# One reduction over three chunks in place of three, for the largest |p| of a row tile

## The edit

The reductions of chunks 0, 1 and 2 become one of 1,536 columns, taken just ahead of the product of chunk 3. `pm` has two columns for a tile in place of four.

```diff
-        pm = [sb(f"pm{b}", [TK, NT, 4]) for b in range(STREAMS)]
+        pm = [sb(f"pm{b}", [TK, NT, 2]) for b in range(STREAMS)]
...
-            def largest_p(b, j, c):
-                dve.wait_ge(p_dve[b], 4 * j + c + 1)
-                link(V.tensor_reduce(pm[b][:, j, c:c + 1], pbuf[b][j][:, c * D:(c + 1) * D], AX, ALU.max, apply_absolute_value=True))
+            def largest_p(b, j, lo, hi):
+                dve.wait_ge(p_dve[b], 4 * j + hi)
+                link(V.tensor_reduce(pm[b][:, j, lo // 3:lo // 3 + 1], pbuf[b][j][:, lo * D:hi * D], AX, ALU.max, apply_absolute_value=True))
 
             def gate_times_up(b, j, c):
                 take(g_act[b])
                 v = pbuf[b][j][:, c * D:(c + 1) * D]
                 n = OWN[b][2 * (c % 2)]
-                if c > 0:
-                    largest_p(b, j, c - 1)
+                if c == 3:
+                    largest_p(b, j, 0, 3)
                 take(u_ps[b])
                 V.scalar_tensor_tensor(v, bank[n + 1][0:TK, :], cB[b][:, 3, j:j + 1], v, ALU.mult, ALU.mult).then_inc(p_dve[b], 1)
 
             def quantise_scale(b, j):
-                largest_p(b, j, 3)
+                largest_p(b, j, 3, 4)
                 after()
-                then(V.tensor_reduce(pc[b][:, 0, j:j + 1], pm[b][:, j, :], AX, ALU.max))
+                then(V.tensor_reduce(pc[b][:, 0, j:j + 1], pm[b][:, j, 0:2], AX, ALU.max))
```

## The computation

```python
def rmsnorm(x):
    return x * jax.lax.rsqrt(jnp.mean(x * x, axis=-1, keepdims=True) + EPS)

def activation_quant(x):
    scale = 127.0 / jnp.clip(jnp.max(jnp.abs(x), axis=-1, keepdims=True), 1e-05, None)
    return jnp.clip(jnp.round(x * scale), -128, 127) / scale

def bitlinear(x, w):
    xn = rmsnorm(x)
    xq = ste(xn, activation_quant(xn))
    wq = ste(w, weight_quant(w))
    return jnp.einsum('bsd,hd->bsh', xq, wq)
gate = jax.nn.silu(bitlinear(x, w_gate))
up = bitlinear(x, w_up)
return bitlinear(gate * up, w_down)
```

## Where the time went without the edit

| what | value |
|---|---|
| median of 3 runs | 362.07 us (361.83 to 363.34) |
| the profiled execution: time, span of the slowest core | 363.35 us, 361.5 us |
| PE busy | 286.9 us (79%) |
| DVE busy, instructions | 241.4 us (67%), 451 |
| ACT busy | 237.3 us (66%) |
| POOL busy | 179.3 us (50%) |
| chain that ended last: PE, DVE, ACT, POOL | 37%, 10%, 6%, 3% of the span |
| the same chain: `DVE pm L1180` | 1% of the span |

### Profiler output for the unedited kernel

The page is one execution under the profiler, slowest core; times in us unless marked ns, Lnnn a source line. Parts: engine busy times, 40 slices in busy tenths (PEclk is TensorE's granted clock), DMA queues, the critical chain, the costliest instruction groups (busy, mean ns, idle before and its releaser), DMA issues.

```text
span 361.5 us, 4395 instructions; the slowest of 8 cores (357.7 to 361.5 us)
## 1 busy us (share of the span) xinstructions
PE 286.9 (79%) x1472; PEld 195.5 (54%) x1472; DVE 241.4 (67%) x451; ACT 237.3 (66%) x395; POOL 179.3 (50%) x228
## 2 busy tenths in 40 slices
PE   6989854682884563697668489999989999999994
PEld 6464433542663452464545454676567486567762
DVE  2313878899999999999999986484873143542011
ACT  1262699997889999899998968765645042134420
POOL 2000069994888688256967403617605762142231
PEclk9989995996796558599999699999999999999999
DMA  8998046662122899300000462000000000001002
GB/s 198 282 349 265 0 123 226 234 232 71 46 60 57 265 334 350 93 0 0 0 2 1 150 209 109 0 2 0 2 2 0 2 0 0 2 0 58 1 0 62
DMA packets 6895, 34.21 MB, mean 95 GB/s; under 512 B 1062, under 2 KB 1594, under 8 KB 4054
## 3 DMA queue, kind: packets, MB, share of 16 engines
q1 hardware_dynamic: 6870, 33.90, 29.3%
HBM read 32.84 MB, written 1.06 MB: 94 GB/s over the span
## 4 chain that ended last, share of the span: by engine, by line
PE 37%; DVE 10%; ACT 6%; issue 3%; POOL 3%; DVEq 0%; POOLq 0%
PE bank L750 8%; PE bank L727 8%; PE bank L675 6%; PE bank L628 4%; PE bank L688 4%; PE bank L708 3%; DVE sbuf L1135 2%; DVE sbuf L1128 2%; ACT L787 1%; POOL sbuf L1359 1%; PE bank L660 1%; PE bank L649 1%; PE bank L697 1%; DVE pm L1180 1%; ACT tbuf L901 1%
## 5 line engine op out<-in xcount | busy, mean ns | idle before, releaser
L1359 POOL TENSOR_TENSOR sbuf<-s1buf,sbuf 128x500 f32<-128x500 f32 x32 | 42.6, 1359 | 16.6 <-PE bank L600 16.3
L563 PE MATMUL bank<-bc,pick 96*128 96x250 bf16 x72 | 15.9, 313 | 31.5 <-DVE sbuf L1128 21.2
L600 PE MATMUL bank<-ident,sbuf 128*125 128x128 f32 x224 | 36.3, 317 | 2.4 <-DVE sbuf L1128 2.2
L1359 POOL TENSOR_TENSOR sbuf<-sbuf 128x500 f32<-128x500 f32 x24 | 35.0, 1482 | 4.9 <-PE bank L600 3.6
L1135 DVE TENSOR_TENSOR_SCAN sbuf<-bank,sbuf 128x1000 f32<-128x1000 f32 x16 | 35.8, 2235 | 2.1 <-ACT bank L884 1.6
L600 PEld LDWEIGHTS bank<-ident,sbuf 128*125 128x125 f32 x224 | 33.6, 228 | 5.3 <-DVE sbuf L1128 2.9
L1128 DVE TENSOR_TENSOR sbuf<-sbuf,bank 128x1000 f32<-128x1000 f32 x28 | 32.8, 1171 | 0.0
L563 PEld LDWEIGHTS bank<-bc,pick 96*128 96x128 bf16 x72 | 5.6, 104 | 39.9 <-DVE sbuf L1128 25.4
L961 ACT ACTIVATE tbuf<-tbuf 128x500 f32<-128x500 int16 x8 | 5.0, 620 | 32.1 <-POOL tbuf L1426 32.0
L1340 POOL TENSOR_SCALAR tbuf<-ident,rinv 128x128 f32<-128x128 f32 x4 | 3.4, 840 | 42.7 <-DVE rinv L1087 42.7
L1426 POOL TENSOR_TENSOR tbuf<-tbuf 128x500 f16<-128x500 f32 x8 | 9.1, 1134 | 22.7 <-DVE tbuf L1274 21.7
(11 more groups left out here) (285 smaller groups left out, 800.7 us busy)
## 6 DMA issues: line engine op xcount, KB each, us to landing
stage<-w_t SPq DMA_DIRECT2D x8, 1024.0 KB, 7.7
stage<-gate_t SPq DMA_DIRECT2D x4, 1024.0 KB, 16.7
stage<-down_t SPq DMA_DIRECT2D x3, 1024.0 KB, 6.2
win<-w_in SPq DMA_DIRECT2D x1, 3072.0 KB, 19.0
sbuf<-b_kept SPq DMA_DIRECT2D x6, 500.0 KB, 7.2
w<-up_t SPq DMA_DIRECT2D x2, 1024.0 KB, 24.7
tbuf<-x SPq DMA_DIRECT2D x3, 448.0 KB
win<-x SPq DMA_DIRECT2D x3, 448.0 KB
```

The lines of the kernel that those rows point to most:

```text
L563: last = mm(bank[n][:, k * SEQ:(k + 1) * SEQ], one_hot, bc[b][:, :], start=True, stop=True)
L600: last = mm(bank[YBANK][0:TK, col0:col0 + P], sx[b][slot + cc][:, k * SEQ + j * TK:k * SEQ + (j + 1) * TK], ident[:, :], is_transpose=True ...
L1359: G.tensor_tensor(sx[b][step % SLOTS].rearrange("p (s n) -> p s n", s=2), dtu[b][:, c, :].unsqueeze(1).to_broadcast([P, 2, SEQ]), bb[:, 2 ...
```

## On the chip

The kernel now needs 0.66% more time.

| | kernel before | changed kernel |
|---|---|---|
| median of 8 runs | 361.88 us (360.96 to 363.34) | 364.36 us (363.02 to 365.98) |
| ratio, 95% interval | | 1.0066 (1.0039 to 1.0094) |
| the profiled execution: time, slowest span | 363.35 us, 361.5 us | 365.88 us, 364.1 us |
| first product of stream 0 to the last scan, cores at full clock | 48.8 to 49.2 us | 50.3 to 50.5 us |
| first product of stream 1 to the last tile's small reduction | 25.9 us | 26.7 us |

The change cost 0.66%, about 2.4 us, where 0.2 us was forecast. The three lower lines are differences of start times in VectorE's timeline, read on every core. The first stretch runs from the first product (L1189) to the last scan (L1135); the second from the first L1189 of stream 1 to the fourth L1194. The two stretches grew by about 1.6 and 0.83 us.

What follows compares the result with a forecast made beforehand. VectorE was taken to bound stream 0, and TensorE stream 1 until the flag, then waits through VectorE's reductions to TensorE's transposes. Minus 0.24 plus 0.45 gave about 0.2 us slower: 362.3 us, range 361.2 to 363.4.

Steps and rivals of the forecast that it cites:

- What the long reduction takes: VectorE, every tile: one reduction of 1,536 elements takes about 1.74 us, against 2.04 us for three of 512.
- VectorE sets the pace of the first stream's stage, so 0.24 us of its work saved is 0.24 us gained: Stream 0, 155 to 184 us: VectorE runs without a gap; 0.12 us saved per tile, about 0.24 us for two.
- The last tile after the flag, 0.45 us on the path: Stream 1's last tile, after the flag tested behind its third chunk: chunk 3's product and TensorE's transposes come 0.45 us later.
- The same delay in stream 1's first tile costs nothing: Stream 1's first tile: the same delay falls beside a busy TensorE and costs nothing.
- The strongest way to be slower, 364.0 us: All four tiles: chunk 3's late product frees a PSUM bank late, stalling TensorE's queue about 0.5 us each; about 364.0 us.

## Review

### Why the prediction was wrong

The forecast was 362.3 us, 0.2 us slower, with a range of 361.2 to 363.4 us; the kernel took 364.36 us, 2.4 us slower by the ratio 1.0066 (1.0039 to 1.0094). The main cause is in the first stream's stage, which grew by 1.6 us on the cores at full clock. The product of chunk 3 comes 0.5 us later behind the long reduction, and ScalarE, which sets the pace from there on, and then TensorE's transposes come 0.5 us later with it. TensorE's idle time ahead of the second transposes grows from 1.37 to 1.97 us, and its granted clock falls from 1.00 to 0.50 for the down projection, which takes 6.59 us for 3.67. VectorE then waits 1.05 us for the row broadcast queued behind it.

- **What the long reduction takes: right.** About 1.74 us was estimated from rows of 512 and 4 elements; it took 1.75 us. The Trainium skill, "VectorE: DVE Perf Modes", section on the TRN2 errata, says that the fixed latency lies between instructions, so that a single large tile pays it once. The trace agrees: three reductions of 0.69 us became one of 1.75 us, and VectorE's busy time fell by 1.1 us.

- **"VectorE sets the pace of the first stream's stage, so 0.24 us of its work saved is 0.24 us gained": wrong, and the step that failed most.** From the first product to the last scan that stage went from 48.8 to 50.4 us on core 1. VectorE had shown no idle time up to 184 us, but it was near others' limits: with two short reductions gone it waited 0.45 us for GpSimd and 0.21 us for ScalarE's silu, which ate the saving. Just behind, in the kernel before, stood an idle 0.40 us that the forecast did not look at, ahead of the scan that needs ScalarE's decays. ScalarE has 0.1 us of idle time in all from the square of chunk 3 to those decays, so it is ScalarE that sets the pace there: the square waits for the product of chunk 3, both come 0.53 us later, and so does that scan, with VectorE idle 0.65 us ahead of it. This later order makes about 0.6 us of the 1.6 us.

- **The clock: not in the forecast at all.** It looked at VectorE's queue and not at what TensorE does in the gap. With six matmuls put into that gap the two cores at full clock kept 1.00, had the down projection back at 3.67 us and took 49.4 and 49.5 us for the stage, where the changed kernel has 50.3 to 50.5 us. That is 0.9 us for a gap filled with useless work. The Trainium skill, "TensorE: Matmul & The Clock Gate", Part 1, says that the gate follows how busy the engine has lately been; the trace agrees, 1.00 with the gap filled and 0.50 with it open, with the same projection behind. The gap's length alone does not decide it. On four cores of the unchanged kernel whose gap was 1.59 to 1.65 us, with a clock of 1.00 ahead of it, two kept 1.00, one lost it in part and one as fully as the changed kernel does (6.62 us). The fall also comes at different moments on cores that otherwise run alike: 25.8 us after the first product on one of those four and 27.8 us on another. On all six cores of the changed kernel it came at 25.5 to 25.9 us, so how often such a core would escape is open.

- **Another TensorE clock, another price.** On cores already at 0.81 ahead of the gap the kernel before takes 49.7 us for the stage (with the first stream as before, 49.3 to 49.8 us in ten cores) and the changed kernel 49.4 to 49.7 us on all but one of ten. VectorE is idle 1.43 us ahead of the scan that needs ScalarE's decays in the kernel before, 0.49 us in the changed one, and the scan starts at the same distance from the first product (30.4 us). The projection, where it takes 5.74 us, delays VectorE by 0.24 us in either kernel, and the change costs the first stream almost nothing. The exception had a projection of 6.73 us, waited 1.24 us and took 50.7 us; with the first stream alone changed three of six such cores did the same (6.65 to 6.73 us, and 50.6 us for the stage).

- **The last tile after the flag, 0.45 us on the path: mechanism right, size half.** It cost 0.83 us: 4.80 us for 3.97 us, and with the second stream alone changed it was 4.80 us too. The term that was mis-sized is the start of the long reduction. It was put right behind the product of chunk 2; but the wait for the silu of chunk 3 stands ahead of it, and that silu came 0.46 us later than the reduction could have begun. With the reduction put ahead of that wait the stretch was 4.37 us, 0.40 us more than before, close to the forecast's 0.45.

- **The same delay in stream 1's first tile costs nothing: right.** From its first product to its last small reduction that tile took 12.1 us for 11.6, and from there to the flag it was 9.9 us for 10.3; the sum is 21.9 us in both.

- **The strongest way to be slower, 364.0 us: right in its size by chance.** It named a stall of TensorE's queue by a late PSUM bank, 0.5 us in each of four tiles. A late bank does show (on core 1 TensorE waits 0.68 us for one in the first stream's second tile), but TensorE's waits for VectorE to free a bank add up to 1.35 us in that stage, for 1.51 us before. What the runs show instead is one wait for a slow projection, one for a silu, and ScalarE's later work. Slower by over 0.5% had been given a chance of 0.08.

The parts for the cores at full clock: 0.9 to 1.0 us by the clock, 0.6 us by the later order in stream 0, 0.83 us after the flag; together about 2.4 us. The share of the later order was taken from the traces and not isolated by a run of its own at full clock.

That this meets the 2.4 us measured is in part luck, because the time is that of the slowest core. In the profiled execution that is a core at 0.81, whose first stage took 49.7 us, 0.9 us more than on the slowest core before, and which began that stage 1.0 us later, ahead of anything that the change touches. The four timed executions of the changed kernel in which no core had so low a mean clock took 363.02 to 364.03 us, 1.1 to 2.2 us over the median before. And where nearly all cores are at 0.81 in both kernels, the medians lie 1.3 us apart. So the two mechanisms are shown, and their sum for a core at full clock, but not that they make up the whole measured difference.

### What to carry to other kernels

Three small operations that each filled a wait are worth less merged than their summed length says: the merged one lands in a single place, and what counts is what stands behind that place. Before crediting a busy engine with time saved, look one step ahead in its inputs (here GpSimd's and ScalarE's) for how soon they could be there, and list the waits ahead of the moved operation that it does not need itself. And when a change makes TensorE's inputs later by half a microsecond, look at the granted clock of the matmuls behind the gap: here 0.6 us more idle time went with 2.9 us more matmul time, and moving the small broadcast ahead of the long projection took away VectorE's wait for it. An engine without idle time in one window is not yet the one that sets the pace: look for the first wait behind the window.

### What the runs showed of the hardware

How the granted clock answered to a gap in TensorE's work (the second gap, 0.77 to 0.85 us, stands between the transposes and the 16 matmuls of the down projection, which take 3.67 us at full clock), on all profiled cores with a clock of 1.00 ahead of the first gap:

| first gap | cores | projection |
|---|---|---|
| 1.36 to 1.37 us | 10 | 3.67 us on eight, 5.03 and 5.04 us on two |
| 1.59 to 1.65 us | 4 | 3.67 us on two, 5.35 and 6.62 us |
| 1.97 to 2.06 us | 8 | 6.33 to 6.61 us on seven, 5.36 us on one |
| filled with six matmuls | 2 | 3.67 us on both |

A third granted clock, 0.81, stood on single pairs of cores. The view of cores of the changed kernel:

```profile
core 4: 364.1 us, clock 0.858
core 5: 362.0 us, clock 0.852
core 6: 360.7 us, clock 0.899
core 7: 361.7 us, clock 0.890
```
